# First stage of a convolution-attention kernel: weighted sums over raw input windows, with the value projection applied to the sums

**Profile.** The page is one execution under the profiler, slowest core; times in us unless marked ns, Lnnn a source line. Parts: engine busy times, 40 slices in busy tenths (PEclk is TensorE's granted clock), DMA queues, the critical chain, the costliest instruction groups (busy, mean ns, idle before and its releaser), DMA issues.

```text
span 591.6 us, 11238 instructions; the slowest of 8 cores (586.6 to 591.6 us)
## 1 busy us (share of the span) xinstructions
PE 539.4 (91%) x4206; PEld 424.1 (72%) x4206; DVE 407.9 (69%) x733; ACT 374.9 (63%) x809; POOL 223.9 (38%) x258
## 2 busy tenths in 40 slices
PE   3789999999959698899999999999999899989997
PEld 2577888888843454478889988898665498657675
DVE  2677898988934354567667777766466669747985
ACT  3377788778753475567777666556475575326885
POOL 3435555565532533013333223233420039204933
PEclk9889999999988799999999999999999999976999
DMA  8800000000000000000000000020081000000400
GB/s 208 250 2 3 2 2 3 3 1 2 3 2 13 4 2 0 1 1 1 2 1 1 1 1 1 0 75 1 11 255 40 1 2 1 1 0 2 142 2 18
DMA packets 7677, 15.69 MB, mean 27 GB/s; under 512 B 3920, under 2 KB 5416, under 8 KB 7240
## 3 DMA queue, kind: packets, MB, share of 16 engines
q1 hardware_dynamic: 7624, 14.97, 8.4%
HBM read 14.43 MB, written 0.28 MB: 25 GB/s over the span
## 4 chain that ended last, share of the span: by engine, by line
PE 72%; DVE 10%; ACT 6%; issue 4%; POOL 3%; DMA 1%; PEldq 1%; PEld 1%; SPq 1%; DVEq 0%; POOLq 0%; ACTq 0%
PE ps L312 10%; PE ps L313 10%; PE ps L314 10%; PE ps L664 6%; PE ps L869 6%; PE ps L630 5%; DVE moe_hl L308 4%; PE ps L651 4%; PE ps L641 2%; POOL prob L2123 2%; PE ps L712 2%; PE ps L788 1%; PE ps L799 1%; PE ps L743 1%; DMA wmaskf<-in_wmask 1%
## 5 line engine op out<-in xcount | busy, mean ns | idle before, releaser
L2156 POOL TENSOR_SCALAR prob<-prob,rsum 128x128 f32<-128x128 f32 (+3 forms) x64 | 47.9, 748 | 133.5 <-DVE rsum L1424 133.5
L308 DVE TENSOR_TENSOR pTl<-ps,pTh 128x512 fp32r<-128x512 f32 (+2 forms) x96 | 50.3, 552 | 46.5 <-ACT pTh L1917 46.3
L1749 ACT ACTIVATE od<-ps 32x256 f32<-32x256 f32 x128 | 47.9, 374 | 33.7 <-PE ps L664 32.6
L2085 POOL TENSOR_TENSOR prob<-prob,sum 128x512 f32<-128x512 f32 x32 | 34.4, 1075 | 71.2 <-DVE sum L1267 71.2
L1917 ACT ACTIVATE pTh<-ps 128x512 fp32r<-128x512 f32 (+2 forms) x96 | 43.6, 489 | 25.0 <-PE ps L869 24.3
L1908 ACT ACTIVATE prob<-ps,nmax 128x128 f32<-128x128 f32 (+3 forms) x64 | 47.5, 743 | 8.5 <-DVE nmax L1418 8.3
L308 DVE TENSOR_TENSOR moe_hl<-moe_h,moe_hh 128x512 fp32r<-128x512 f32 x48 | 47.9, 1023 | 7.2 <-ACT moe_hh L1989 5.5
L1418 DVE TENSOR_REDUCE nmax<-ps 128x1 f32<-128x128 f32 (+3 forms) x64 | 48.0, 749 | 0.2 <-PE ps L859 0.2
L869 PE MATMUL ps<-ident,prob 128*128 128x128 f32 x288 | 43.2, 277 | 1.0 <-POOL prob L2156 0.8
L664 PE MATMUL ps<-probT,vw 64*128 64x128 f32 x512 | 37.6, 286 | 4.0 <-ACT vw L1740 3.9
L630 PEld LDWEIGHTS ps<-k,qm 64*64 64x64 f32 x1024 | 33.1, 137 | 11.2 <-issue 11.2
(11 more groups left out here) (336 smaller groups left out, 1476.0 us busy)
## 6 DMA issues: line engine op xcount, KB each, us to landing
moe_w<-in_moe_w SPq DMA_DIRECT2D x2, 2048.0 KB, 12.7
X<-in_x SPq DMA_DIRECT2D x4, 512.0 KB, 8.9
moe_cb<-rows SPq DMA_DIRECT2D x4, 512.0 KB, 7.3
wqkvT<-in_wqkv SPq DMA_DIRECT2D x1, 1536.0 KB, 12.5
moe_w<-in_moe_w SPq DMA_DIRECT2D x2, 512.0 KB
taps<-in_taps SPq DMA_DIRECT2D x1, 928.0 KB
wmaskf<-in_wmask SPq DMA_DIRECT2D x1, 768.0 KB
wproj<-in_wproj SPq DMA_DIRECT2D x1, 512.0 KB, 12.2
```

Of the source, the lines that this page charges most:

```text
L308: return eng.tensor_tensor(dst, whole, high.bitcast(F32), ALU.subtract)
L1749: ins = act.activation(od[r, n % 2, :, :, :].rearrange("p h s q -> p s h q"), own, ACT.Copy)
L2156: pool.tensor_scalar(pr, pr, rsum2[:, s % 4:s % 4 + 1], 1.0, ALU.mult, ALU.mult).then_inc(nm_done, 1)
```

**Old kernel.**

- time, median of 3 runs: 594.74 us (593.08 to 595.08)
- the profiled execution: 593.55 us, span of its slowest core 591.6 us
- spans of the 8 cores: 586.6 to 591.6 us
- TensorE busy: 539.4 us, 91% of the span
- VectorE, ScalarE, GpSimd busy: 407.9, 374.9, 223.9 us
- read from HBM: 14.43 MB

**Reference program.**

```python
x = x + _L0_conv_ref(_gn(x), L0_conv_w_qkv, L0_conv_b_qkv)      # x: (4, 128, 32, 32)

# _gn: 32 groups of 4 channels, (g - m) / sqrt(s + eps), no affine part
# _L0_conv_ref:
qkv = einsum('nchw,dc->ndhw', x, w_qkv) + b_qkv[None, :, None, None]
Q, K, V = qkv[:, :128], qkv[:, 128:256], qkv[:, 256:]
# Kp, Vp: padded by 2 on each side; k_win, v_win: the 25 shifted copies; m_win: inside the image
scores = einsum('ngdhw,ngdhwk->nghwk', qh, kh)
scores = where(m_win[None, None], scores, -inf)
att = softmax(scores, axis=-1)
out = einsum('nghwk,ngdhwk->ngdhw', att, vh)
```

**Patch.** The value projection is linear, so it can be put behind the weighted sum: the sum over the window is taken of the raw, zero-padded input, which the host lays out token by token (`xwin`, 64 keys x 2 blocks on the partitions, 128 channels in the free dimension, 256 KB a band), and which comes by DMA into four buffers. ScalarE copies the sums out of PSUM in one instruction that applies the group norm to them (scale `grstd`, bias `gshift` = -mean x rstd), ordered by head. Then four matmuls, each with a 128x32 slice of the value weights (two heads) and the 256 columns of these two heads, write 32 output rows each (`values`). VectorE's `own_heads` reads them directly from PSUM. The values of a band come an iteration later, between the scores and the weighted sums of the next band, and all that follows (`own_heads`, `add_x`) is an iteration later too. The normalised input `xband` stays for the projections of queries and keys.

```diff
@@ -39,6 +39,7 @@
 GROUPS = B * NB
 
 
+WINS = 4
 ORDER = [0, 2, 1, 3, 4, 6, 5, 7]
 
 
@@ -184,8 +185,9 @@
         prob = sb("prob", [P, 4, NB, KB], where=sA)
         sum0 = sb("sum0", [P, 2, NB], where=sA)
         probT = sb("probT", [P, 2, NB // 2, P], where=sA)
-        vw = sb("vw", [P, 2, NB // 2, P], where=sA)
-        od = sb("od", [P, 2, 2, NB, QB], where=sA)
+        xwin = sb("xwin", [P, WINS, NB // 2, P], where=sA)
+        gshift = sb("gshift", [P, B], where=sA)
+        uT = sb("uT", [P, 2, H0, NB, QB], where=sA)
         upd = sb("upd", [P, 2, P], where=sA)
         sA.close()
 
@@ -375,8 +377,9 @@
             "gst_ready", "gst_mm", "gstd_ready", "wmask_ready", "xpad_ready", "pj0_mm", "pj0_out"))
         qm_ready, s0_ready, sub_done, exp_done, rsum0_ready, norm0_done, upd_ready = (sem(n) for n in (
             "qm_ready", "s0_ready", "sub_done", "exp_done", "rsum0_ready", "norm0_done", "upd_ready"))
-        pt_mm, pt_out, v0_mm, v0_out, pv0_done, od_out, x0_done = (sem(n) for n in (
-            "pt_mm", "pt_out", "v0_mm", "v0_out", "pv0_done", "od_out", "x0_done"))
+        pt_mm, pt_out, v0_mm, pv0_done, u0_out, x0_done = (sem(n) for n in (
+            "pt_mm", "pt_out", "v0_mm", "pv0_done", "u0_out", "x0_done"))
+        d_win = [sem(f"d_win{k}") for k in range(WINS)]
 
 
         th_mm, th_out, pg_mm, pg_out, pg_ready, gT_mm, gT_out = (sem(n) for n in (
@@ -541,8 +544,17 @@
             sp.dma_start(wmaskf[:], A["wmask"]).then_inc(d_mask, 16)
             for b in range(1, B):
                 sp.dma_start(X[:, b * N:(b + 1) * N], A["x"][b]).then_inc(d_x[1], 16)
+            def windows(n):
+
+                wait(sp, pv0_done, n - WINS + 1)
+                sp.dma_start(xwin[:, n % WINS, :, :], A["xwin"][n]).then_inc(d_win[n % WINS], 16)
+
+            for n in range(WINS):
+                windows(n)
             load(1, W_STAGE2)
             load(2, W_STAGE3)
+            for n in range(WINS, GROUPS):
+                windows(n)
 
             for b in range(B):
                 image = slice(b * MK, (b + 1) * MK)
@@ -579,7 +591,7 @@
 
                 def group_means(k, images, step):
 
-                    pe.wait_ge(gst_ready, 2 * k + 1 + step)
+                    pe.wait_ge(gst_ready, 3 * k + 1 + step)
                     if step == 0:
                         wait(pe, pj0_out, PIECES * k)
                         pe.matmul(ps[:, 6, images], group4[:], gmv[:, images, 0], start=True, stop=True).then_inc(gst_mm, 1)
@@ -642,28 +654,27 @@
                                           prob[:, n % 4, 2 * m:2 * m + 2, :].rearrange("p s k -> p (s k)"), ident[:])
                     mm.then_inc(pt_mm, 1)
 
-                def values(n):
-
-                    b, i = divmod(n, NB)
-                    wait(pe, v0_out, n)
-                    for m in range(NB // 2):
-                        j = ORDER[2 * m]
-                        mm = pe.matmul(ps[:, 3, m * P:(m + 1) * P],
-                                       xband[:, b % 2, i, BS * j:BS * j + 2 * WIN, :].rearrange("p x y -> p (x y)"),
-                                       w0[:, 2 * P:3 * P], start=True, stop=True)
-                    mm.then_inc(v0_mm, 1)
-
                 def weighted(n):
 
                     wait(pe, pt_out, n + 1)
-                    wait(pe, v0_out, n + 1)
-                    wait(pe, od_out, n)
+                    pe.wait_ge(d_win[n % WINS], 16 * (n // WINS + 1))
+                    wait(pe, u0_out, n)
                     for m in range(NB // 2):
                         for u in range(2):
                             keys = slice(u * KB, (u + 1) * KB)
-                            mm = pe.matmul(ps[:, 4 + u, m * P:(m + 1) * P], vw[keys, n % 2, m, :], probT[keys, n % 2, m, :],
+                            mm = pe.matmul(ps[:, 4 + u, m * P:(m + 1) * P], xwin[keys, n % WINS, m, :], probT[keys, n % 2, m, :],
                                            start=True, stop=True)
                     mm.then_inc(pv0_done, 1)
+
+                def values(n):
+
+                    wait(pe, u0_out, n + 1)
+                    wait(pe, upd_ready, n)
+                    for g in range(4):
+                        rows = slice(g * 2 * D0, (g + 1) * 2 * D0)
+                        mm = pe.matmul(ps[rows, 3, 0:2 * P], w0[:, 2 * P + g * 2 * D0:2 * P + (g + 1) * 2 * D0],
+                                       uT[:, n % 2, 2 * g:2 * g + 2, :, :].rearrange("p h s q -> p (h s q)"), start=True, stop=True)
+                    mm.then_inc(v0_mm, 1)
 
                 for step in range(2):
                     group_means(0, FIRST, step)
@@ -672,11 +683,10 @@
                 pe.wait_ge(d_const, 16 * len(W_CONST))
                 pe.wait_ge(wmask_ready, 1)
                 pe.wait_ge(identb_ready, 1)
-                for n in range(GROUPS + LAG0):
+                for n in range(GROUPS + LAG0 + 1):
                     old = n - LAG0
-                    if old >= 0:
+                    if 0 <= old < GROUPS:
                         transposes(old)
-                        values(old)
                     if n in FOLD_AT:
                         fold(FOLD_AT.index(n))
                     if n in (3, 4):
@@ -685,7 +695,9 @@
                         for b, m in pieces_at(n):
                             project(b, m)
                         scores(n)
-                    if old >= 0:
+                    if old >= 1:
+                        values(old - 1)
+                    if 0 <= old < GROUPS:
                         weighted(old)
                 end_stage(pe, 0)
 
@@ -1229,10 +1241,12 @@
 
                     dve.wait_ge(gstd_ready, k + 1)
                     link(dve.reciprocal(grstd[:, images], gstd[:, images]))
+                    dve.scalar_tensor_tensor(gshift[:, images], gmean[:, images], -1.0, grstd[:, images], ALU.mult, ALU.mult)\
+                       .then_inc(gst_ready, 1)
 
                 def pad(b):
 
-                    wait(dve, v0_mm, NB * (b - 1))
+                    wait(dve, pj0_mm, PIECES * (b - 1))
                     x = X[:, b * N:(b + 1) * N].rearrange("p (i x y) -> p i x y", x=WW, y=BS)
                     band = xband[:, b % 2, :, 2:2 + WW, :]
 
@@ -1244,9 +1258,9 @@
 
                 def own_heads(n):
 
-                    wait(dve, od_out, n + 1)
+                    wait(dve, v0_mm, n + 1)
                     wait(dve, x0_done, n - 1)
-                    even, odd = (od[:, n % 2, h, :, :].rearrange("p s q -> p (s q)") for h in range(2))
+                    even, odd = (ps[:, 3, h * P:(h + 1) * P] for h in range(2))
                     link(dve.tensor_scalar(upd[:, n % 2, :], even, parity[:, 0:1], b0[:, 2:3], ALU.mult, ALU.add))
                     dve.scalar_tensor_tensor(upd[:, n % 2, :], odd, parity[:, 1:2], upd[:, n % 2, :], ALU.mult, ALU.add)\
                        .then_inc(upd_ready, 1)
@@ -1271,9 +1285,9 @@
                     step(0, FIRST)
                 dve.wait_ge(fill_done, 2)
                 pad(0)
-                for n in range(GROUPS + LAG0 + 1):
-                    if n >= LAG0 + 1:
-                        own_heads(n - LAG0 - 1)
+                for n in range(GROUPS + LAG0 + 2):
+                    if n >= LAG0 + 2:
+                        own_heads(n - LAG0 - 2)
                     if n < GROUPS:
                         below_max(n)
                     if 1 <= n <= GROUPS:
@@ -1734,20 +1748,15 @@
                     pr = prob[:, n % 4, :, :].rearrange("p j k -> p (j k)")
                     act.activation(pr, pr, ACT.Exp).then_inc(exp_done, 1)
 
-                def copy_values(n):
-                    wait(act, v0_mm, n + 1)
-                    wait(act, pv0_done, n - 1)
-                    act.activation(vw[:, n % 2, :, :].rearrange("p m c -> p (m c)"), ps[:, 3, :], ACT.Copy).then_inc(v0_out, 1)
-
-                def copy_own(n):
-
-                    wait(act, pv0_done, n + 1)
-                    wait(act, upd_ready, n - 1)
-                    for k in range(P // 32):
-                        r = slice(32 * k, 32 * (k + 1))
-                        own = ps[r, 4:6, :].rearrange("p u (m c) -> p (u m) c", c=P)[:, :, r].rearrange("p s (h q) -> p s h q", q=QB)
-                        ins = act.activation(od[r, n % 2, :, :, :].rearrange("p h s q -> p s h q"), own, ACT.Copy)
-                    ins.then_inc(od_out, 1)
+                def copy_sums(n):
+
+                    b = n // NB
+                    act.wait_ge(pv0_done, n + 1)
+                    act.wait_ge(gst_ready, 3 if b == 0 else 6)
+                    wait(act, v0_mm, n - 1)
+                    act.activation(uT[:, n % 2, :, :, :].rearrange("p h s q -> p s h q"),
+                                   ps[:, 4:6, :].rearrange("p u (m h q) -> p (u m) h q", h=H0, q=QB),
+                                   ACT.Identity, bias=gshift[:, b:b + 1], scale=grstd[:, b:b + 1]).then_inc(u0_out, 1)
 
                 deviations(0, FIRST)
```

(13 more changed lines are left out.)

**Predicted.** TensorE was taken to bound the first stage. Saving 9.9 us over about 29 bands, losing 0.5 us in the drain and regaining 0.5 us in the first bands gave about 10 us less: 585.0 us, range 581.0 to 591.5.

**Effect.** Slower: a run takes 1.1% more time than it did.

The changed kernel took 600.36 us (median of 4 runs, 599.75 to 601.34), where the kernel before took 594.2 us beside it. The ratio is 1.0106, with an interval of 1.0082 to 1.013: it is slower by about 6 us, where 10 us less had been forecast. Ratios, and core spans given over several executions, leave out those in which the cores of a die ran at a lower clock throughout.

The account below looks back on a forecast made before the run.

Parts of the forecast that it names:

- The bound and the gain of a band: First stage: TensorE bounds; value matmuls fall from 0.89 to about 0.55 us a band, 9.9 us over about 29 bands.
- The durations on the other engines: First stage: ScalarE's merged copy takes 1.2 us; VectorE's second update, 0.857 us from SBUF, is no longer from PSUM.
- The longer drain: End of the first stage: the later position of the values costs about 0.5 us.
- The other engines should not take over: First stage: ScalarE's copy hides behind 0.59 + 1.08 us of transposes and scores; VectorE and window transfers do not bound.
- The start: First bands of the first stage: ScalarE's relief may give about 0.5 us back.
- The strongest way to a slower kernel: Value matmuls: 32-row tiles do not run side by side, 0.89 us more a band, about 620 us; slower overall had 0.09.

Follow-up runs that it names:

- the kernel with the early heads: The changed kernel with VectorE's `own_heads` moved ahead of padding an image and making the low halves of folded weights: 596.33 us, ratio to before 1.0037.

**Why the prediction was wrong.**

It was forecast that the change saves 10 us (585.0 us for 594.7 us). It took 6 us more, 600.36 us for 594.2 us beside it.

- **The bound and the gain of a band: right; the sum over the bands matches by luck.** It was said that TensorE bounds the first stage, that the value projection costs 0.89 us for each of the 32 bands of the images, and that four matmuls with 32 output rows run side by side and need about 0.55 us, which over 29 bands gives 9.9 us. They took 0.57 us in the chain of waits. In the 24 bands that nothing disturbs the stage won 9.9 us, where 24 times the forecast 0.34 us would be 8.2 us. On the core looked at, the early ones of these bands won 0.32 or 0.33 us each, later ones 0.40 us, and the last three 2.6 us together, because the kernel before had waited there for ScalarE to copy the values out, 1.3 us each time. This second gain was not in the forecast. The Trainium skill, page "TensorE: Matmul & The Clock Gate", section "Why this matters for your kernels", states that matmuls with few output rows run concurrently when each writes its own 32 partitions, 2.38 times as fast for three of them. The trace agrees: 1,024 columns that would take 2 x 0.89 = 1.78 us in sequence (an estimate from the old value matmuls) took 0.57 us, 3.1 times as fast for four.
- **The durations on the other engines: right.** ScalarE's merged copy was put at 1.2 us and took 1.205 us. VectorE's second update instruction, said to be no longer when read from PSUM, fell from 857 to 351 ns. The longer drain, put at 0.5 us, was 0.5 us.
- **"The other engines should not take over": the first wrong step.** It weighed the busy times and durations of the engines, and not the order in which VectorE works nor the buffers between the engines. Before, ScalarE emptied the sums into two buffers in SBUF, and TensorE did not wait for VectorE's `own_heads`, which puts the heads together. After, the values lie in a single PSUM bank until `own_heads` reads them, and twice in the stage VectorE pads an image (2.06 us) and makes the low halves of folded weights (1.28 us) first. TensorE stood for 2.8 us each time on the slowest core, and on seven of eight cores its clock fell to 0.5 for 3.4 or 6.8 us around the second of them. The two places took 2.7 and 4.1 us more than before on the mean of the cores. With `own_heads` moved ahead of the long instructions, and nothing else changed, they gave back 1.9 and 3.3 us of this, the second stage began 4.5 us earlier and the kernel took 596.3 us.
- **The start: a loss where a small gain was put.** It was said that ScalarE's relief would give back about 0.5 us in the first bands. The fourth of the 32 bands (band 3) began 3.9 us later: 1.2 us of it arose before band 0, 1.7 us from there to band 2 and 1.0 us in band 2. Less work of TensorE between its waits, and with it longer stretches at clock 0.5, is a part (10.2 to 20.5 us at half before band 3 for 3.4 to 6.8 us): with filling matmuls in the gaps of the kernel with the early heads band 3 came 1.1 us earlier. The transfers are not: with all of them added to the kernel before, band 3 came 0.4 us later, and with 28 of 32 taken away from the changed kernel it stayed where it was. The rest of the 3.9 us was not taken apart, and its cause is open.
- **What lies behind the first stage: left out of the sum.** It was taken for fixed. The slowest core after began its second stage 1.2 us later than the slowest before, and then took 346.8 us for 343.6 us to the output projection of the state-space stage (the middle) and 73.8 us for 71.6 us from there to the end (the last stretch), for the same instructions: 5.3 of its 6.5 us. Its clock was at half for 6.8 us near 440 us, where no core had it before, and for 17 us and again 3.4 us behind the start of the output projection. For the last stretch it is shown that this is set by when the work arrives: ten added matmuls near 500 us in the kernel before (2.1 us) made it 4.6 us slower, with 73.5 to 74.1 us for the last stretch on all cores of the profiled execution for 68.4 to 71.6 us; five in the kernel with the early heads (1.1 us) made it 4.6 us faster, 591.7 us for 596.3 us, with 68.7 or 68.8 us on seven cores. It holds without added work too: in the kernel before, the clock fell 5.75 to 5.82 us after the start of the output projection on three cores and stayed at half for 17 us, and 5.88 to 6.37 us after it on the other five and stayed there for 3.4 us. The page "TensorE: Matmul & The Clock Gate" of the Trainium skill, section "What's actually happening", says that the window in which the hardware looks at the engine's activity is free-running and does not reset when the kernel starts. The trace agrees, in that the same instructions are granted another clock on cores where they come a little earlier or later.
- **The strongest way to a slower kernel** was said to be that the 32-row tiles do not overlap (620 us). They overlapped. The rivals that came true, a new wait through a lost buffer and the clock, were not in the list, and so 0.84 for faster was far too sure.

So the kernel got slower for two reasons. Inside the first stage the gain of 9.9 us is spent: 6.8 us at the two places where TensorE waits for `own_heads` (5.2 us of it shown by moving `own_heads`), 3.9 us in the start (cause open for the most part), 0.5 us in the drain, and the stage ends 1.4 us later on the mean of the cores. Behind it, half-clock stretches in unchanged code add 5.3 us on the slowest core, 2.1 us of it in the last stretch, where the shifts show the cause, and 3.2 us in the middle, where the traces alone speak: the eight cores, of three kernels with the change, that had 6.8 us at half near 440 us took 346.8 to 347.8 us for the middle, and the others of the kernels with the change at most 344.2 us. No experiment moved that stretch. With the order mended and the later work moved by five matmuls that compute nothing, the change is worth what the measurement can just see: 591.7 us, a ratio of 0.996 (0.9935 to 0.9986). That this shift falls well is a matter of where this program's last stages lie. What the last stretch would cost with another first stage can't be forecast from these traces to better than the 67.4 to 74.1 us that were seen.

**What to carry to other kernels.**

When a change takes a copy away between two engines, look for the buffer that went with it: ask of each PSUM bank who empties it, what stands ahead of that reader in its own program, and for how long. An engine that is idle a third of the time, as VectorE was here, can still hold up the bottleneck where its program has a long instruction; put the short read that frees a bank ahead of the long work. In a long program like this one, a gain or loss of 1 or 2 us in one stage can come out as 4 or 5 us, of either sign, by the clock of a later one. So judge a change by the length of its own stage on all cores as well as by the time of the slowest core, and shift the later stages by a little to see whether a loss there belongs to the change.

**What the runs showed of the hardware.**

- Four float32 matmuls of 128x32 by 256 columns took 0.57 us in the chain. By the 0.89 us of 512 columns with 128x128 weights, 1,024 columns would take 1.78 us, an estimate, 3.1 times as long.
- VectorE's two update instructions on 128x128 elements took 592 and 857 ns on the mean with their operands in SBUF (core 2 before) and 380 and 351 ns with one of them in PSUM. Before, the second took 0.35 us where no instruction of GpSimd overlapped it in the timeline and 1.01 to 1.03 us where one did, but for one of 0.44 us; the first took 0.34 to 0.35 us without overlap and up to 0.93 us with it. After, the second took 0.35 us every time.
- 8 MB of transfers beside a full TensorE did not lengthen its bands: 57.9 us from band 17 to 31 with them and without them.
- The same last stretch of instructions took 67.4 to 68.9 us on cores where the clock was at half for 0 or 3.4 us at its begin, and 70.7 to 74.1 us where it was for 10.2 to 23.9 us. Five added matmuls of 1.1 us in all made the whole program 4.6 us shorter.
- With all eight cores running this float32 kernel (TensorE 90% busy on the slowest), TensorE was granted the full clock for most of the span (mean 0.944 to 0.968 after); a clock of 0.81 stands in the profiled executions on two cores only, for 7.3 us.
